# A token, convolution and feed-forward front end run over two batch halves, with expert matmuls split by columns

## The chip, the core and the metric

The kernel runs on one core of a Trainium2 chip. The metric is the device time of one execution in microseconds. A core has TensorE (PE, matmuls; PEld is its weight load), VectorE (DVE), ScalarE (ACT) and GpSimd (POOL), which run their own instruction lists and wait for each other by semaphores; SyncE (SP) and others start DMA transfers.

## What is computed

64 sequences of 200 tokens go through three blocks, everything in float32. The reference, cut to what matters:

```python
x = item_emb[input_ids] + pos_emb[None]          # 64 x 200 x 64
x = layernorm(x)
for l in range(2):                               # the token block
    f = rfft(x, axis=1)
    y = irfft(f * w[l], n=200, axis=1)           # a circular convolution along the sequence
    x = layernorm(y + x)
    h = gelu(x @ d1[l] + b1) @ d2[l] + b2        # 64 -> 256 -> 64
    x = layernorm(h + x)
h = x + attention(layernorm(x))                  # 8 heads, sigmoid scores
h = h + experts(layernorm(h))                    # 8 experts 64 -> 256 -> 64, best two of each token
```

## The kernel before

**Layout.** A sequence is cut into two halves of S = 100 positions; position is the partition. There are 128 tiles (sequence times half), each 100 x 64 values; tensor X (XC in another view) holds the normalized tiles, Z those ahead of a normalization. A group is GT = 8 tiles, so there are 16 groups, and NC = 400 columns hold the transposed tiles of one.

**Tokens.** POOL fetches embedding rows with 100 indirect DMAs, one per tile row of Z (L286). One gather fills 128 partitions: 100 tiles arrive as they are used, and the partitions from 100 on hold the last 28 tiles turned by 90 degrees (`TAIL`, `TURN`). VectorE takes them in eight steps (`STEPS`: five of 16 tiles, then 8, 8, 4): add the position rows POS, centre (L375, L377), and after a square on ScalarE (L313) `scale`, a chain of small Newton instructions (L392 to L399) and two products (L401 for the turned rows, L403 for the others). The turned rows are transposed back by TensorE in two parts (L357, L355) and copied by VectorE and ScalarE (L209). Between the steps VectorE prepares the filters, the attention weights and the expert weights (L436 to L475).

**Convolution.** The circular convolution is a matmul per channel with a Toeplitz tile T of 100 x 200, made by a DMA of 312.5 KB for CH = 4 channels from a filter in DRAM (`load_filter`, four buffers). A step `conv` has 4 channels with two matmuls each over all 128 tiles, and there are 16 steps per layer:

```python
nc.tensor.matmul(yp, T[b][:, c, 0:S], xh, start=True, stop=False)
last = nc.tensor.matmul(yp, T[b][:, c, S:], swap, start=False, stop=True)
```

A float32 matmul shows as two records in the trace. VectorE stores each step's PSUM tile to Z with a bias (`store`, L519).

**Feed-forward.** Each group is centred, squared (ACT), gets its root from POOL (L645, L647), is scaled, transposed (L668), multiplied up (L678) with an affine (L627) ahead and four gelus (L636) behind, multiplied down (L687), gets its residual (L581), is transposed back (L696) and normalized again; POOL writes it to X (L652). Layer 0 runs all 16 groups, layer 1 only AHEAD = 2; attention takes the other 14 along. Tokens, convolution and feed-forward are separate program blocks with a barrier between them, so nothing of one overlaps the next.

**Attention** (L1107 is the matmul of its helper `halves`, which splits every matmul of 128 output rows into two of 64).

**Experts.** A group's `transpose_in` (L784), `logits` (L1499, L1500), `transpose_weights` (L1508) and `transpose_out` (L1539) lie between the 8 experts' steps. A step has four `up` pairs (L1516, L1517: 128 output rows, float16 high and low parts), then `down`: two matmuls m_PW of 64 rows (L1526) and four m_PY of 64 rows (L1532). ScalarE applies gelu (L1474), VectorE multiplies by the routing weight (L1370, L1375), POOL accumulates (L1436).

The order on each engine is the order in which the code writes it.

Of the kernel before, what the change touches and what calls it, by code (L numbers as in the profile page):

```python
# [5 lines left out]
F32 = mybir.dt.float32  # L6
# [17 lines left out]
GT = 8  # L24
# [58 lines left out]
def build(nc, x, emb, pos, ln0_w, ln0_b, cw, fln_w, fln_b, d1_w, d1_b, d2_w, d2_b, iln_w, iln_b,  # L83
# [16 lines left out]
    with ctx:  # L100
# [48 lines left out]
        with ExitStack() as st:  # L149
            IDX = sb(st, "IDX", [P, S], I32)  # L150
            POS = sb(st, "POS", [P, S, HID])
# [23 lines left out]
            AP_ = pb(st, "AP_", [P, HEADS, HID])  # L175
            BP_ = pb(st, "BP_", [P, HEADS, HID])
            PB = pb(st, "PB", [P, 512])
            B1P = PB[:, 0:2 * EXPERTS].rearrange("p (e c) -> p e c", c=2)
            MXT = PB[0:4, 128:128 + P]
            MXB = PB[:, 256:260]  # L180
            with ExitStack() as early:
                KP = pb(early, "KP", [HID, LAYERS, 512])
                TP = pb(early, "TP", [HID, 3, HEADS, HID])
            TURN = pb(st, "TURN", [HID, HID, 32])
            LOADS = {}
# [3 lines left out]
            AT_ONCE = 4  # L189
            MAX_AT = 3  # L190
            NSTEPS = len(STEPS)
            EARLY = 4
            assert STEPS[EARLY][0] == HID
            ROOTS = 3
            NEWTON = 3 + 3 * ROOTS
            SUM, CEN = ([sb(st, f"n_{n}{i}", shape) for i in range(2)] for n, shape in
                        (("SUM", [P, NT]), ("CEN", [P, NT, HID])))
            SQ = [Z[:, S:S + NT, :], sb(st, "n_SQ1", [P, NT, HID])[:]]
            SS, RS, RT = (sb(st, f"n_{n}", [P, NT]) for n in ("SS", "RS", "RT"))

            block = st.enter_context(nc.Block())

            QH = HID // 4
            rows = slice(P - 32, P)

            def turn_out(copy, part, q):

                own, src = ((slice(0, HID), slice(0, HID)), (slice(HID, S), slice(0, S - HID)))[part]
                copy(XC[own, S // 2:, q * QH:(q + 1) * QH, :],  # L209
                     TURN[src, q * QH:(q + 1) * QH, 4:].rearrange("s h (b u) -> s b h u", u=2)  # L210
                     ).then_inc(sem(f"turn_copied{q % 2}"), 1)

            @block.sync
            def _(sp):
                small = sem("small_loads")
                n = 0
                with nc.allow_non_contiguous_dma(reason="small parameters"):
                    ids = x.rearrange("b (u s) -> (b u) s", u=2)
                    sp.dma_start(IDX[0:S, :], ids[0:S, :].rearrange("t s -> s t")).then_inc(sem("ids_loaded"), 16)
                    sp.dma_start(IDX[S:P, :], ids[S:TILES, :]).then_inc(sem("ids_loaded"), 16)  # L220
                    sp.dma_start(POS2[:], pos.rearrange("(u s) h -> s u h", u=2)).then_inc(sem("pos_loaded"), 16)
                    for u in range(2):
                        sp.dma_start(POS[S + u:P:2, :, :], pos[u * S:(u + 1) * S, :].partition_broadcast((P - S) // 2)
                                     ).then_inc(sem("turn_pos_loaded"), 16)
# [49 lines left out]
                for g in range(NBUF):  # L274
                    load_filter(sp, 0, g)
# [4 lines left out]
            @block.gpsimd  # L280
            def _(pool):
                pool.wait_ge(sem("ids_loaded"), 32)


                for t in range(S):
                    nc.gpsimd.indirect_dma_start(  # L286
                        Z[:, t, :], None, emb, bass.IndirectOffsetOnAxis(ap=IDX[:, t:t + 1], axis=0)
                    ).then_inc(sem(f"gathered{t // GT}"), 16)
            @block.scalar
            def _(act):  # L290

# [4 lines left out]

                act.wait_ge(sem("pos_loaded"), 16)
                for t, n in STEPS:
                    nc.scalar.copy(POS[0:S, t:t + n, :].rearrange("s (b u) h -> s b u h", u=2),
                                   POS2[:].unsqueeze(1).broadcast_to([S, n // 2, 2, HID])).then_inc(sem("pos_filled"), 1)  # L300

# [8 lines left out]
                for g in range(NSTEPS):  # L310
                    act.wait_ge(sem("n_cen"), g + 1)
                    n = STEPS[g][1]
                    nc.scalar.activation(SQ[g % 2][:, 0:n], CEN[g % 2][:, 0:n], ACT.Square,  # L313
                                         scale=HID ** -0.5).then_inc(sem("n_sq"), 1)
                    if g == EARLY + 1:
                        turn_act(0)
                turn_act(1)

            @block.tensor
            def _(pe):  # L320
# [27 lines left out]
                for part, steps in enumerate((EARLY, NSTEPS)):  # L348
                    pe.wait_ge(sem("n_tail"), steps)
                    for q in range(4):  # L350
                        if part:
                            pe.wait_ge(sem(f"turn_copied{q % 2}"), q // 2 + 1)
                        for h in range(q * QH, (q + 1) * QH):
                            if part:
                                last = nc.tensor.transpose(TURN[0:S - HID, h, :], TAIL[:, h, :], EYE[rows, rows])  # L355
                            else:
                                last = nc.tensor.transpose(TURN[:, h, :], Z[rows, 0:HID, h], EYE[rows, rows])  # L357
                        last.then_inc(sem("turned"), 1)

            @block.vector  # L360
            def _(dve):
# [5 lines left out]
                def centre(g, b):  # L367
# [4 lines left out]
                    dve.wait_ge(sem("pos_filled"), g + 1)  # L372
                    nc.vector.tensor_tensor(xg, xg, POS[:, t:t + n, :], ALU.add).then_inc(sem("pos_added"), 1)
                    dve.wait_ge(sem("pos_added"), g + 1)
                    nc.vector.reduce_sum(SUM[b][:, 0:n], xg, AX_X).then_inc(sem("n_sum"), 1)  # L375
                    dve.wait_ge(sem("n_sum"), g + 1)
                    nc.vector.scalar_tensor_tensor(CEN[b][:, 0:n], SUM[b][:, 0:n].unsqueeze(2).broadcast_to([P, n, HID]),  # L377
                                                   -1.0 / HID, xg, ALU.mult, ALU.add).then_inc(sem("n_cen"), 1)

                def scale(g, b):  # L380
# [10 lines left out]
                    ss, rs, rt = SS[:, 0:n], RS[:, 0:n], RT[:, 0:n]  # L391
                    chain(v.reduce_sum(ss, SQ[b][:, 0:n], AX_X))  # L392
# [3 lines left out]
                    for _ in range(ROOTS):  # L396
# [3 lines left out]
                    tail = Z[rows, t:t + n, :] if g < EARLY else TAIL[:, :, t - HID:t - HID + n].rearrange("p h t -> p t h")  # L400
                    v.tensor_tensor(tail, CEN[b][rows, 0:n], rs[rows].unsqueeze(2).broadcast_to([32, n, HID]),  # L401
                                    ALU.mult).then_inc(sem("n_tail"), 1)
                    v.tensor_tensor(XC[0:S, t // 2:(t + n) // 2, :, :].rearrange("p b h u -> p b u h"),  # L403
                                    CEN[b][0:S, 0:n].rearrange("p (b u) h -> p b u h", u=2),
                                    rs[0:S].rearrange("p (b u) -> p b u", u=2).unsqueeze(3).broadcast_to([S, n // 2, 2, HID]),
                                    ALU.mult).then_inc(sem("n_norm"), 1)

# [5 lines left out]
                def tokens(g):  # L413

                    at_once = g >= AT_ONCE
                    if g == AT_ONCE:
                        scale(g - 1, (g - 1) % 2)
                    centre(g, g % 2)
                    if at_once:
                        scale(g, g % 2)  # L420
                    elif g > 0:
                        scale(g - 1, (g - 1) % 2)
# [1191 lines left out]
```

## Time and profile before

| | |
|---|---|
| time, median of 3 runs | 1449.9 us (1448.33 to 1452.75) |
| the profiled execution | 1449.41 us, its span 1447.6 us |
| mean granted TensorE clock | 0.976 |
| PE, PEld busy | 1216.8 us (84%), 812.6 us (56%) |
| DVE, ACT, POOL busy | 970.2 us (67%), 895.4 us (62%), 569.1 us (39%) |
| DMA | 22.59 MB |

Busy time is the time in which an engine runs an instruction, over the whole span; it is an average over stages with different limits, so the rows below are taken by stage. A row by time gives start, duration, engine, line, operation, output<-input, and for matmuls rows*columns of the weights; "x8" merges eight. "[0.36 <-ACT ...]" is idle time ahead of it and what ended it. A mean duration of a matmul is its latency; the pitch between two starts is what it costs.

### The profile page before, as it was taken

The page shows a single profiled execution, that of the slowest core. Times are in us where ns is not written, and L with a number is a line of the kernel's source. Part 1 is how long each engine was busy: PE and PEld are TensorE (multiplying, and loading weights), DVE is VectorE, ACT ScalarE, POOL GpSimd, SP SyncE. Part 2 cuts the span into 40 slices and gives each one's busy share as a digit, 9 for nine tenths or more (in the row PEclk, how much of TensorE's full clock was granted, in tenths as well). Part 3 has the DMA queues.
Part 4 walks back from the last instruction along what each step waited for, and adds up shares of the span by engine and source line. Part 5 has one row for each costly group of instructions (what it writes and reads, how often), then busy time and mean ns, then how long its engine had stood idle before and what let it go on. Part 6 is the DMA issues. An engine that isn't in the chain of part 4 may idle for free. (4 is left out here: it accounts for less than half of the span.)

```text
span 1447.6 us, 34415 instructions
## 1 busy us (share of the span) xinstructions
PE 1216.8 (84%) x12899; PEld 812.6 (56%) x12899; DVE 970.2 (67%) x1822; ACT 895.4 (62%) x1534; POOL 569.1 (39%) x612
## 2 busy tenths in 40 slices
PE   0141479977499999999999999998999999999998
PEld 0141464455277777777777777785444444444443
DVE  0179658944566667676677666665777778778774
ACT  2010017722277777777777777775778777777775
POOL 5778017941112222222222221112655655654653
PEclk9999989988699999999999999998999999999999
DMA  4621130011000000000000000000000000000000
GB/s 53 126 63 20 35 112 1 0 55 53 1 2 2 2 0 0 0 0 0 0 0 0 0 0 0 1 2 1 7 7 7 12 6 6 11 6 6 11 6 12
DMA packets 52782, 22.59 MB, mean 16 GB/s; under 512 B 35060, under 2 KB 50842, under 8 KB 52698
## 3 DMA queue, kind: packets, MB, share of 16 engines
q1 hardware_dynamic: 49525, 18.53, 5.7%
q0 software_dynamic: 3200, 3.28, 1.3%
q8 instruction: 38, 0.62, 0.2%
q14 instruction: 19, 0.15, 0.0%
HBM read 18.37 MB, written 3.43 MB: 15 GB/s over the span
## 5 line engine op out<-in xcount | busy, mean ns | idle before, releaser
L1474 ACT ACTIVATE m_G<-m_PH,B1S,SC 128x400 f32<-128x400 f32 x512 | 309.7, 690 | 69.9 <-PE m_PH L1517 69.9
L1060 ACT ACTIVATE a_AT<-a_PS,SC 100x800 f32<-100x800 f32 x256 | 237.4, 928 | 27.7 <-PE a_PS L1107 23.7
L888 DVE TENSOR_TENSOR a_TS<-a_PTT,a_TS 64x400 f16<-64x400 f32 x256 | 146.4, 572 | 83.2 <-ACT a_TS L1039 78.4
L1107 PE MATMUL a_PS<-a_TS,a_H 128*64 128x200 f16 (+1 forms) x2048 | 199.1, 250 | 0.0
L1107 PE MATMUL a_PS<-a_TS,a_L 128*64 128x200 f16 (+1 forms) x2048 | 198.8, 249 | 0.0
L1195 PE MATMUL a_PO<-a_AT,a_U 100*64 100x200 f32 x2048 | 196.1, 332 | 0.0
L1532 PE MATMUL m_PY<-m_G,W2S 128*64 128x400 f32 x1024 | 194.6, 502 | 0.0
L1039 ACT CAST a_TS<-a_PTT 64x400 f16<-64x400 f32 x256 | 124.3, 485 | 83.3 <-PE a_PTT L1107 79.1
L1516 PE MATMUL m_PH<-m_H,W1S 128*128 128x400 f16 x512 | 172.5, 337 | 0.0
L1436 POOL TENSOR_TENSOR m_ACC<-m_ACC,m_YW 128x400 f32<-128x400 f32 x112 | 116.7, 1042 | 142.0 <-DVE m_YW L1375 142.0
L1517 PE MATMUL m_PH<-m_L,W1S 128*128 128x400 f16 x512 | 171.8, 336 | 0.0
L987 POOL TENSOR_TENSOR a_RS<-a_SS,EPS_L 100x4 f32<-100x4 f32 x32 | 6.5, 202 | 410.2 <-DVE a_SS L864 410.2
L1195 PEld LDWEIGHTS a_PO<-a_AT,a_U 100*64 100x64 f32 x2048 | 144.4, 137 | 16.0
L880 DVE COPY a_U<-a_PU 100x512 f32<-100x512 f32 x128 | 88.3, 690 | 74.0 <-PE a_PU L1107 72.8
L1107 PEld LDWEIGHTS a_PS<-a_TS,a_L 128*64 128x64 f16 (+1 forms) x2048 | 120.7, 104 | 17.5 <-issue 6.2
L1107 PEld LDWEIGHTS a_PS<-a_TS,a_H 128*64 128x64 f16 (+1 forms) x2048 | 120.6, 104 | 16.3 <-issue 5.2
L286 POOL DMA_INDIRECT Z<-in_L_tok_item_emb_dram,IDX x100 | 107.9, 1079 | 39.9 <-issue 30.2
L1375 DVE SCALAR_TENSOR_TENSOR m_YW<-m_PY,B2S,m_WBS 128x400 f32<-128x400 f32 x128 | 81.1, 634 | 54.1 <-PE m_PY L1532 48.4
L1532 PEld LDWEIGHTS m_PY<-m_G,W2S 128*64 128x64 f32 x1024 | 72.2, 137 | 54.2 <-issue 50.5
L1370 DVE COPY m_WBS<-m_PW 128x400 f32<-128x400 f32 x128 | 73.1, 571 | 30.3 <-PE m_PW L1526 25.4
L1516 PEld LDWEIGHTS m_PH<-m_H,W1S 128*128 128x128 f16 x512 | 50.5, 99 | 70.2 <-ACT m_G L1474 42.5
L621 ACT ACTIVATE f_SQ<-f_CEN 100x512 f32<-100x512 f32 x36 | 21.2, 623 | 90.9 <-DVE f_CEN L560 90.9
(227 smaller groups left out, 2305.7 us busy)
## 6 DMA issues: line engine op xcount, KB each, us to landing
T<-kernels_dram SPq DMA_DIRECT2D x32, 312.5 KB
out_dram<-m_OUT SPq DMA_DIRECT2D x16, 200.0 KB
Z<-in_L_tok_item_emb_dram,IDX POOLq DMA_INDIRECT x100, 3.3
W1N<-in_L_ffn_W_dram SPq DMA_DIRECT2D x2, 512.0 KB
POS<-in_L_tok_pos_emb_dram SPq DMA_DIRECT2D x2, 350.0 KB
W1R<-in_L_ffn_W_dram SPq DMA_DIRECT2D x1, 512.0 KB
W2S<-in_L_ffn_W_dram SPq DMA_DIRECT2D x1, 512.0 KB
D1Z<-in_L_tok_d_w_dram SPq DMA_DIRECT2D x2, 128.0 KB
```

The lines of the kernel that those rows point to most:

```text
L286: nc.gpsimd.indirect_dma_start(Z[:, t, :], None, emb, bass.IndirectOffsetOnAxis(ap=IDX[:, t:t + 1], axis=0)).then_inc(sem(f"gathered{t // ...
L880: nc.vector.tensor_copy(U[b][:, i, :, :].rearrange("s h d -> s (h d)"), PU[0:S, :]).then_inc(sem("a_u_sb"), 1)
L888: nc.vector.tensor_tensor(ts[other, h % 2, :], PTT[own, 0:NC], ts[own, h % 2, :], ALU.subtract).then_inc(sem("a_tlow"), 1)
L1039: nc.scalar.copy(TS[h // 2 % 2][own, h % 2, :], PTT[own, 0:NC]).then_inc(sem("a_tcast"), 1)
L1060: nc.scalar.activation(AT[k][:], PS[k % 2][0:S, :, 0:NC], ACT.Tanh, scale=SC[0:S, 0:1]).then_inc(sem("a_tanh"), 1)
L1107: last = nc.tensor.matmul(out[lo:hi], w[:, lo:hi], x, **flags)
L1195: last = nc.tensor.matmul(PO[bb * HID:(bb + 1) * HID, 0:SEQ], U[b][:, 2 * bb + jc, h, :], AT[h % 4][:, bb, jc * SEQ:(jc + 1) * SEQ], start ...
L1436: nc.gpsimd.tensor_tensor(ACC[b][:], ACC[b][:], YW[e % 2][:], ALU.add).then_inc(sem("m_acc"), 1)
L1474: nc.scalar.activation(G[e % 2][:, k, c, :], PH[i][:, 0:NC], ACT.Gelu, bias=B1S[:, e, c:c + 1], scale=SC[:, 2:3]).then_inc(sem("m_gelu"), 1)
L1516: nc.tensor.matmul(PH[i][:, 0:NC], w, EH2[b][:, k, :], start=True, stop=False)
L1517: nc.tensor.matmul(PH[i][:, 0:NC], w, EL2[b][:, k, :], start=False, stop=True).then_inc(sem("m_h"), 1)
L1532: last = nc.tensor.matmul(PY[k * HID:(k + 1) * HID, 0:NC], W2S[:, e, c, :], G[e % 2][:, k, c, :], start=(c == 0), stop=(c == 1))
```

## The change

- *Gathers.* ScalarE's queue loads positions straight into Z, ScalarE copies the rest there, and POOL's gathers add onto them (`compute_op=ALU.add`). VectorE's position add goes. The index load is split in three.
- *Tokens.* Centring works in place; the second product covers all 128 partitions, and ScalarE copies the turned rows (`token_tail`). Centre and scale of one step follow each other.
- *Blocks.* Tokens, both convolutions and the feed-forward of 18 groups (16 of layer 0, 2 of layer 1) become one block without barriers. Iterations k = 0 to 22 each take stages of several groups (`steps_of`, a stage with lag j works on group k - j).
- *Convolution.* It runs over 32 sequences at a time (64 columns), 16 steps per half and layer, 64 in all, each with its own filter load. Steps 0 to 15 come after token step 3; 16 to 31 in iterations 4 to 7; 32 to 47 in 12 to 15; 48 to 63 in iteration 19. Two PSUM banks of 8 channels replace four of 4.
- *Feed-forward.* Three PSUM banks for up instead of four, one for down instead of two.
- *Experts.* `up`, `logits`, `transpose_in` and `transpose_out` go through `column_halves`: two matmuls of 64 output rows (or 64 and 36); the transposes become plain matmuls with the unit matrix.

```diff
@@ gathers and tokens
-                    sp.dma_start(IDX[0:S, :], ids[0:S, :].rearrange("t s -> s t")).then_inc(sem("ids_loaded"), 16)
...
+                    sp.dma_start(IDX[0:S, 0:NT], ids[0:NT, :].rearrange("t s -> s t")).then_inc(sem("ids_loaded"), 16)
+                    sp.dma_start(IDX[0:S, NT:], ids[NT:S, :].rearrange("t s -> s t")).then_inc(sem("all_ids_loaded"), 16)
...
+                    nc.gpsimd.indirect_dma_start(
+                        Z[:, t, :], None, emb, bass.IndirectOffsetOnAxis(ap=IDX[:, t:t + 1], axis=0), compute_op=ALU.add
+                    ).then_inc(sem(f"gathered{t // GT}"), 16)
...
-                    nc.vector.tensor_tensor(xg, xg, POS[:, t:t + n, :], ALU.add).then_inc(sem("pos_added"), 1)
...
-                    v.tensor_tensor(tail, CEN[b][rows, 0:n], rs[rows].unsqueeze(2).broadcast_to([32, n, HID]),
-                                    ALU.mult).then_inc(sem("n_tail"), 1)
@@ scalar
+                for k in range(ALL + LAGMAX):
+                    steps_of(k, [(lambda g, b: square(0, g, b), 0), (affine, 1), (gelu, 1), (lambda g, b: square(1, g, b), 3)])
+                    if 1 <= k <= 3:
+                        token_square(EARLY + k)
+                        token_tail(EARLY + k)
+                    if k == 4:
+                        turn_act(1)
@@ tensor
+                def conv(m):
+
+                    half = m // CSTEPS % 2
+                    j = m // 2
+                    pe.wait_ge(sem(f"filter_loaded{m % NBUF}"), 16 * (m // NBUF + 1))
+                    if m % 2 == 0:
+                        if j >= 2 and j not in (8, 9):
+                            pe.wait_ge(sem("conv_out"), j - 1)
...
+                    for c in range(CH):
+                        h = m % CSTEPS * CH + c
+                        xh = XC[0:S, half * (BATCH // 2):(half + 1) * (BATCH // 2), h, :]
+                        yp = YP[j % 2][:, m % 2 * CH + c, :]
+                        nc.tensor.matmul(yp, T[m % NBUF][:, c, 0:S], xh, start=True, stop=False)
+                        last = nc.tensor.matmul(yp, T[m % NBUF][:, c, S:], xh[:, :, ::-1], start=False, stop=True)
+                    last.then_inc(sem("conv_mm"), 1)
...
+                pe.wait_ge(sem("prepared_all"), 1)
+                pe.wait_ge(sem("n_norm"), EARLY)
+                for m in range(CSTEPS):
+                    conv(m)
+                pe.wait_ge(sem("n_tail"), EARLY)
+                turn(0)
+                for k in range(ALL + LAGMAX):
+                    steps_of(k, [(transpose_in, 1), (transpose_out, 3), (up, 1), (down, 2)])
+                    if k == 4:
+                        pe.wait_ge(sem("n_tail"), NSTEPS)
+                        turn(1)
+                    if 4 <= k < 8:
+                        for m in range(CSTEPS + 4 * (k - 4), CSTEPS + 4 * (k - 3)):
+                            conv(m)
+                    if 12 <= k < 16:
+                        if k == 12:
+                            pe.wait_ge(sem("f_norm1"), GROUPS // 2)
+                        for m in range(2 * CSTEPS + 4 * (k - 12), 2 * CSTEPS + 4 * (k - 11)):
+                            conv(m)
+                    if k == 19:
+                        pe.wait_ge(sem("f_norm1"), GROUPS)
+                        for m in range(3 * CSTEPS, 4 * CSTEPS):
+                            conv(m)
@@ vector
+                token(3)
+
+                for j in range(8):
+                    store(j)
+                turn_dve(0)
+                dve.wait_ge(sem("turned"), 4)
+                token(EARLY)
+                for k in range(ALL + LAGMAX):
+                    if k in (8, 16):
+                        j = 2 * k - 2 if k == 8 else 2 * k - 10
+                        store(j)
+                        store(j + 1)
+                    steps_of(k, [(centre_in, 0), (scale_in, 1), (residual, 3), (lambda g, b: squares(0, g, b), 0),
+                                 (lambda g, b: squares(1, g, b), 4), (centre_out, 3), (affine_out, 5)])
+                    if 1 <= k <= 3:
+                        token(EARLY + k)
...
+                    if k == 19:
+                        for j in range(24, 32):
+                            store(j)
@@ experts
+        def column_halves(out, w, x, m, **flags):
+
+            for lo in range(0, m, HID):
+                hi = min(lo + HID, m)
+                last = nc.tensor.matmul(out[lo:hi], w[:, lo:hi], x, **flags)
+            return last
...
-                    nc.tensor.matmul(PH[i][:, 0:NC], w, EH2[b][:, k, :], start=True, stop=False)
-                    nc.tensor.matmul(PH[i][:, 0:NC], w, EL2[b][:, k, :], start=False, stop=True).then_inc(sem("m_h"), 1)
+                    column_halves(PH[i][:, 0:NC], w, EH2[b][:, k, :], P, start=True, stop=False)
+                    column_halves(PH[i][:, 0:NC], w, EL2[b][:, k, :], P, start=False, stop=True).then_inc(sem("m_h"), 1)
```

How the order moves on VectorE, at the end of the tokens. Before, the last token step is followed by a copy of turned rows, two branches into the next block, and the stores of the first convolution:

```order
L401 TENSOR_TENSOR m_XN<-n_CEN,n_RS 32x4x64
L403 TENSOR_TENSOR X<-n_CEN,n_RS 100x2x2x64
L209 COPY X<-TURN 36x14x32 x2
L149 UNCONDITIONAL_BRANCH
L515 UNCONDITIONAL_BRANCH
L519 TENSOR_TENSOR Z<-YP_0,CBIAS 100x4x128
L519 TENSOR_TENSOR Z<-YP_1,CBIAS 100x4x128
```

After, the product of token step 3 is followed by the eight stores of the first burst, and only then by token step 4:

```order
L583 TENSOR_TENSOR X<-Z,n_RS 128x8x2x64
L601 TENSOR_TENSOR Z<-YP,CBIAS 100x8x64 x8
L227 COPY X<-YP 64x14x32 x2
L558 TENSOR_REDUCE n_SUM<-Z 128x16
L560 SCALAR_TENSOR_TENSOR Z<-n_SUM,Z 128x1024
L575 TENSOR_REDUCE n_SS<-Z 128x16
```

The stores moved ahead of four of the eight token steps.

On ScalarE, the token squares (n_SQ or Z, written by turns). Before, they follow each other, with the copies of turned rows between them and no other work:

```order
L313 ACTIVATE Z<-n_CEN 128x1024
L313 ACTIVATE n_SQ<-n_CEN 128x1024
L313 ACTIVATE Z<-n_CEN 128x1024
L313 ACTIVATE n_SQ<-n_CEN 128x512
L209 COPY X<-TURN 64x14x32 x2
L313 ACTIVATE Z<-n_CEN 128x512
L313 ACTIVATE n_SQ<-n_CEN 128x256
L209 COPY X<-TURN 36x14x32 x2
```

After, at iterations 1 and 2, a square of a token step stands behind a group's affine and its four gelus:

```order
L374 ACTIVATE f_MEM<-f_MEM 100x512 x2
L381 ACTIVATE f_XT<-f_PT,FB,FW 128x400
L391 ACT_TABLE_LOAD
L391 ACTIVATE f_G<-f_PH,D1B 128x400 x4
L361 ACTIVATE n_SQ<-Z 128x512
L370 COPY m_XN<-X 32x8x64
L374 ACTIVATE f_MEM<-f_MEM 100x512
L381 ACTIVATE f_XT<-f_PT,FB,FW 128x400
L391 ACTIVATE W1N<-f_PH,D1B 128x400 x4
L361 ACTIVATE Z<-Z 128x512
```

On TensorE, in the experts, round the transposes of the next group's input. Before:

```order
L1517 MATMUL m_PH<-m_L_0,W1S 128x400
L1526 MATMUL m_PW<-m_WT,SEL 64x400 x2
L1532 MATMUL m_PY<-m_G,W2S 64x400 x4
L784 MATMUL m_PT<-EYE,m_XN 128x100 x8
L1516 MATMUL m_PH<-m_H_0,W1S 128x400
L1517 MATMUL m_PH<-m_L_0,W1S 128x400
```

After, every row but the transposed routing weights is 64 rows wide:

```order
L819 MATMUL m_PH<-m_L_0,W1S 64x400 x2
L1573 MATMUL m_PW<-m_WT,SEL 64x400 x2
L1579 MATMUL m_PY<-m_G,W2S 64x400 x4
L819 MATMUL m_PT<-EYE,m_XN 64x100 x16
L819 MATMUL m_PH<-m_H_0,W1S 64x400 x2
L819 MATMUL m_PH<-m_L_0,W1S 64x400 x2
```

## Rows read from the trace of the kernel before

**Rows 1.** windows of the whole run: us, busy us and instructions by engine, granted clock, DMA

```profile
201.40:309.00 107.60, 86.04 (x384) 45.01 (x384) 82.40 (x128) 65.99 (x113) 79.98 (x80) 0.92 0.04 12
...
341.90:372.90 31.00, 13.25 (x48) 6.51 (x48) 14.69 (x22) 8.64 (x14) 8.16 (x8) 0.73 0.00 1
...
1001.00:1447.60 446.60, 433.15 (x2841) 199.64 (x2840) 335.44 (x700) 336.37 (x569) 238.01 (x264) 0.99 0.04 8
```

**Rows 2.** TensorE by time, a convolution in full swing: start, us, instruction

```profile
177.01 0.38 PE L509 MATMUL YP<-X,T 100*100 100x128 f32 x2
177.23 0.38 PE L510 MATMUL YP<-X,T 100*100 100x128 f32 x2
```

**Rows 3.** window with filter loads queued, columns as in rows 1

```profile
176.00:186.00 10.00, 10.00 (x93) 10.00 (x92) 5.58 (x6) 0.00 (x0) 0.00 (x0) 1.00 0.58 171
```

**Rows 4.** TensorE by time, feed-forward in full swing

```profile
230.94 1.56 PE L687 MATMUL f_PY<-f_G,D 128*64 128x400 f32 x8 [0.34 <-ACT f_G L636]
...
232.92 2.85 PE L678 MATMUL f_PH<-f_XT,D1Z 128*128 128x400 f32 x8
...
236.53 1.56 PE L687 MATMUL f_PY<-f_G,D 128*64 128x400 f32 x8 [0.36 <-ACT f_G L636]
```

**Rows 5.** chain that ended last, expert stage: start, us, what

```profile
1187.89 0.28 PE m_PH L1516
...
1189.35 0.29 PE m_PW L1526 x2
...
1231.32 0.57 PE m_PT L1539 x4
...
1234.88 0.84 PE m_PT L784 x8
```

**Rows 6.** TensorE by time, attention, matmuls of equal half width

```profile
702.00 0.34 PE L1107 MATMUL a_PTT<-a_L,AS 128*64 128x400 f16 x2
702.17 0.25 PE L1107 MATMUL a_PS<-a_TS,a_H 128*64 128x200 f16 x2
...
706.95 0.91 PE L1107 MATMUL a_PU<-EYE,a_XN 100*64 100x100 f32 x16
707.68 0.26 PE L1107 MATMUL a_PS<-a_TS,a_H 128*64 128x200 f16 x2
```

**Rows 7.** costliest groups, the gathers: busy, mean ns, idle before

```profile
L286 POOL DMA_INDIRECT Z<-in_L_tok_item_emb_dram,IDX x100 | 107.9, 1079 | 39.9 <-issue 30.2
```

**Rows 8.** VectorE by time, the prepared weights

```profile
73.98 1.21 DVE L373 TENSOR_TENSOR Z<-Z,POS 128x1024 f32<-128x1024 f32 x1
...
104.92 0.15 DVE L461 TENSOR_SCALAR MX<-PB 128x4 f32<-128x4 f32 x1
...
115.72 1.23 DVE L373 TENSOR_TENSOR Z<-Z,POS 128x1024 f32<-128x1024 f32 x1
```

**Rows 9.** VectorE by time, one token step of 16 tiles

```profile
133.78 1.23 DVE L377 SCALAR_TENSOR_TENSOR n_CEN<-n_SUM,Z 128x1024 f32<-128x1024 f32 x1
136.13 1.22 DVE L392 TENSOR_REDUCE n_SS<-Z 128x16 f32<-128x1024 f32 x1 [1.12 <-ACT Z L313]
...
139.71 1.95 DVE L401 TENSOR_TENSOR m_XN<-n_CEN,n_RS 32x1024 f32<-32x1024 f32 x1
141.69 1.23 DVE L403 TENSOR_TENSOR X<-n_CEN,n_RS 100x1024 f32<-100x1024 f32 x1
```

**Rows 10.** TensorE by time, 128 weight columns with few moving ones

```profile
76.09 3.67 PE L333 MATMUL AP_<-WXT 64*128 64x64 f32 x16 [3.08 <-ACT WXT L305]
...
82.97 6.93 PE L340 MATMUL PB<-LB,W1R 64*128 64x1 f32 x32
```

**Rows 11.** TensorE and ScalarE by time, first up and gelus

```profile
209.61 4.49 PE L678 MATMUL f_PH<-f_XT,D1Z 128*128 128x400 f32 x8 [1.63 <-ACT f_XT L627]
...
213.47 1.27 ACT L636 ACTIVATE f_G<-f_PH,D1B 128x400 f32<-128x400 f32 x2 [0.19 <-PE f_PH L678]
```

**Rows 12.** groups by line, the logits: busy us, mean ns, idle before

```profile
L1499 PE MATMUL m_PT<-WRS,m_H 128*100 128x8 f16 x128 | 13.8, 190 | 1.8 <-PEq L794 1.8
```

More of the change, by code:

```diff
@@ new lines, in square, with affine @@
+                def square(i, g, b):
+                    act.wait_ge(sem(f"f_cen{i}"), g + 1)
+                    nc.scalar.activation(SQ[b][:, i], CEN[b][:, i], ACT.Square, scale=HID ** -0.5).then_inc(sem(f"f_sq{i}"), 1)
+                def affine(g, b):
+                    l = g // GROUPS
+                    act.wait_ge(sem("f_xt"), g + 1)
+                    if g >= 2:
+                        act.wait_ge(sem("f_r"), g - 1)
+                    nc.scalar.activation(XT[b][:], PT[:, 0:NC], ACT.Identity, bias=FB[:, l:l + 1],
+                                         scale=FW[:, l:l + 1]).then_inc(sem("f_xt_sb"), 1)
@@ new lines, in gelu @@
+                def gelu(g, b):
+                    l = g // GROUPS
+                    if g >= 2:
+                        act.wait_ge(sem("f_y"), g - 1)
+                    for i in range(4):
+                        par, c = divmod(i, 2)
+                        act.wait_ge(sem("f_h"), 4 * g + i + 1)
+                        nc.scalar.activation(G[b][:, par, c, :], PH[(4 * g + i) % 3][:, 0:NC], ACT.Gelu,
+                                             bias=D1B[:, l, c:c + 1]).then_inc(sem("f_gelu"), 1)
@@ L354, in _, with turn @@
+                def turn(part):
+                    for q in range(4):
+                        r = 4 * part + q
+                        if r == 0:
+                            pe.wait_ge(sem("conv_out"), 8)
+                        if r >= 2:
+                            pe.wait_ge(sem(f"turn_copied{r % 2}"), r // 2)
+                        for i in range(QH):
+                            h = q * QH + i
                             if part:
-                                last = nc.tensor.transpose(TURN[0:S - HID, h, :], TAIL[:, h, :], EYE[rows, rows])
+                                last = nc.tensor.transpose(TURN[q % 2][0:S - HID, i, :], TAIL[:, h, :], EYE[rows, rows])
@@ new lines, in down @@
+                def down(g, b):
+                    l = g // GROUPS
+                    pe.wait_ge(sem("f_gelu"), 4 * g + 4)
+                    if g:
+                        pe.wait_ge(sem("f_r"), g)
+                    for c in range(2):
+                        for par in range(2):
+                            last = nc.tensor.matmul(PY[par * HID:(par + 1) * HID, 0:NC], D2[:, l, c, :],
+                                                    G[b][:, par, c, :], start=(c == 0), stop=(c == 1))
+                    last.then_inc(sem("f_y"), 1)
@@ L457, in _ @@
                 nc.vector.tensor_scalar(MDIAG[:], EYE[0:4, 0:4], MROW[:], None, ALU.mult).then_inc(sem("max_diag"), 1)
-                for g in range(2, MAX_AT):
-                    tokens(g)
+                token(2)
                 dve.wait_ge(sem("max_all"), 1)
@@ L1538, in transpose_out @@
                     for p in range(GT // 2):
[L1539 removed]
+                        last = column_halves(PT[0][:, p * P:(p + 1) * P], ACC[b][:, p * S:(p + 1) * S], EYE[:], S,
+                                             start=True, stop=True)
                     last.then_inc(sem("m_ot"), 1)
```

487 lines of the change are left out of this document (213 added, 274 removed).

## The prediction

> **What bounds the kernel now.** I read the stage windows first [rows 1]: attention (372.9 to 1001 us) is not edited, so the change can act on the 373 us ahead of it and on the 447 us of experts behind it. Ahead of it stand, one after the other, tokens on VectorE to 168 us, a convolution of 33 us, feed-forward to 309 us, a second convolution of 33 us, and 31 us for only two groups of the second layer, at a granted clock of 0.73: after idle stretches TensorE spends part of its time on the lower of its two clock levels (1.2 against 2.4 GHz). The convolution is TensorE's: two matmul records start every 0.22 us [rows 2]. Its filters move at 171 GB/s with loads queued [rows 3]: 320,000 bytes (312.5 KB) take 1.8 to 1.9 us, hardly less than the 1.76 us of its 16 records. A feed-forward group takes 5.6 us, and TensorE fills it except for 0.36 us [rows 4]. In the experts TensorE is busy 433 of 447 us [rows 1], and the chain runs through it; there each change between full-width and half-width matmuls shows as 0.10 us: a first m_PH of 0.28 and an m_PW of 0.29 [rows 5], where 400 columns of attention's equal-width matmuls cost 0.17 [rows 6].
>
> **The change, part by part.** *Gathers.* A gather costs POOL 1.48 us with its issue gap [rows 7]. The adding form is not in the trace. Nothing excludes a gain of nothing; I take the same 1.48, from the only row of that engine. The start moves from 10 to about 7 us. Token step 3 needs gather 63 by 118 us, so (118-7-4)/64 = 1.67 us per gather is the point from which it shows.
>
> *Tokens.* VectorE starts on the prepared filters at 68.4 us as before and reaches 74.0 [rows 8]. Removed per step of 16 tiles: the position add and the strided tail copy (1.2 us each). Left: centre 2.5, ScalarE's square 1.1 in which VectorE now waits (steps are no longer overlapped), scale 4.8: 8.3 us, or 5.7 and 4.0 for the short steps [rows 9], scaled by size. Walk: scale(0) and centre(1) to 81.3; the bias matmuls on TensorE end only at 89.9 [rows 10]; maxima 3.6; scale(1) 4.8; 0.5; token 2 8.3; casts 10.8 (104.92 to 115.72 [rows 8]); token 3 8.3: **126.3 us**, when the first half-batch convolution may start. It was 168.
>
> *Convolution by halves.* The number of matmuls doubles at 64 columns. Lower bound: half of a record, 0.055 us. Upper bound: a weight load and its matmul in series, 0.085+0.053. Nearest rows: 128 weight columns with 64 moving ones start every 0.229 us, with one moving column every 0.217, at the lower clock [rows 10]. So loading sets the pace, and it goes with the weight columns: 100/128 of 0.229, halved for the higher clock, is 0.09 us. A step of 4 channels is 16 records, 1.44 us, and there are 64 steps: 92 us where there were 56. The filters are read twice too, one load of 1.8 us per step. Where 16 steps run in one burst, four are preloaded and the other twelve go by the loads: 1.44+1.8+12x1.8+1.44 = 26.3 us, 27.7 for the cold first one. Where 4 steps stand in an iteration, all are preloaded: 5.8 us.
>
> *What queues behind.* VectorE's order puts the eight stores of the first burst ahead of token 4, so it sits idle through most of it: burst to 154.0, store 1.1, turning 3.5 (TensorE transposes, VectorE and ScalarE copy), token 4 8.3, first group's centre 2.7: 169.6. In iterations 1 to 3, ScalarE's order has affine and four gelus ahead of the token's square. Cold, they end 5.1 us after the up matmul starts (209.61 to 214.7, [rows 11]). Iteration 1: centre 1.3, wait for POOL's root 0.7, scale 0.7, squares 0.7, token centre 1.4; from the scale on, transposes 0.9, affine 0.8 and 5.1 run beside it, and then square 0.6 and scale 3.6: 13.9 us. The next two, 13.2 and 13.4 by the same sum, with residual and output centre in the third. Iteration 4 up to its convolution: 3.3 to the transposes, 4.6 up, 1.6 down, 4 turning: 13.9. Convolution starts at 224.0.
>
> *Steady iterations.* TensorE alone 5.2 plus 5.8: 11.0 with a convolution, 5.6 without [rows 4]; one bank for down and three for up add waits on the residual that the 0.36 us now idle covers. Iterations 8 and 16 start with a store that waits for the last convolution: 8.4 each. So 5.8+3x11+8.4+3x5.6+4x11+8.4+2x5.6 = 127.6: 351.6 us. In iteration 19 the last scale_out comes 5.3 us in (squares, root 2.0, product 1.2), then the burst 26.3, a store 1.1 and the tail of group 17 (residual, transpose, centre, square, two times three products) 8.1: **392.4 us** against 372.7, **+19.7**.
>
> *Experts.* Removed: 14 of 16 changes of width per group (two stay round the transposed weights) at 0.10: -1.4 us. Added: input transposes become full matmuls. Four tiles took 0.73 in that form [rows 6], so eight 1.46 against 0.75, the chain's 0.84 less its switch [rows 5]: +0.7. Output transposes +0.4 by the same rule. Logits: twice the records of 8 columns. Their 16 matmuls now span some 0.8 us a group (13.8 us in 16 groups [rows 12]), so the price lies between nothing and 0.8; I take 0.1, since halves run side by side in [rows 6]. At the transposed weights VectorE's chain was 0.2 late already, and TensorE's gain there turns into waiting: +0.2. Sum 0.0 per group, bounds -0.2 and +0.8, times 16: **-4 to +12 us, taken as 0**.
>
> The Trainium skill, TensorEngine Tiling, Gotcha 2, holds that column tiling excludes fast weight loading, which speaks against the halves: m_PH would pay for slower loads. The trace does not bear it out as a cost: f16 pairs of 400 columns started 0.17 us apart in attention.
>
> Sum against the profiled run's own 1449.4 us (span 1447.6): 1449.4+19.7+0 = **1469 us**. The median shown is 1449.9, 0.5 higher.
>
> **Rivals.** *Half the batch costs half (ends on the other side).* If loading weights hides completely, a step takes 0.88 us instead of 1.44. For it: at 100x128 the load is fully hidden. Against: [rows 10]. In the 32 interleaved steps it gives -18, in the bursts, still held by the filters, -2: 1449, no change. If the filters too came in 0.88 us, bursts shrink by 12 and 10 more: about 1429. It decides at a record of 0.075 us in the interleaved part (-8) together with a load under 1.3 us; [rows 3] speaks against the latter. In the Trainium skill, TensorE: Matmul & The Clock Gate, "Back-to-back issue gap", a warm gap is N/2.4 ns plus 2.5, which knows only the moving columns and is this rival. Chances 0.12 for 1449, 0.06 for 1429.
>
> *Slow adding gathers.* At 2.0 us each, token 3 starts at 139 instead of 118: +21, 1490. Nothing in the trace speaks for or against. 0.09.
>
> *Experts dearer.* Logits at full price: +12, 1481. 0.08.
>
> *Front chain shorter.* If TensorE keeps its higher clock between iterations 1 and 4, up and gelu take 2.7 instead of 5.1, four times: -10, 1459. 0.10.
>
> **How the numbers follow.** The forecast has 0.55 and its own range is 1455 to 1486 (0.08 to 0.10 us per record, loads 1.7 to 2.0). 1442 to 1494 takes in the rivals but the cheapest and the tail of the slow gathers. A measurement tells 0.3% (4.4 us) from no change. Faster takes the 1429 case, part of the 1449 one and the forecast's tail: 0.12; no change 0.13; slower 0.75.
>
> **What would show it.** Right: conv records every 0.09 us warm; VectorE idle some 20 us between about 126 and 155; iterations 1 to 3 near 13 us; no 31 us stage; attention's first reduce near 393; m_PH pairs 0.17 apart without a step at the change to m_PW, input transposes 1.46 us, group period 27.2. Wrong: records at 0.06, filters landing faster than 1.5 us, gathers above 1.67 us, or an expert period that moves by more than 0.5 us.

## The result: slower by 6.7%, and where the time lies

The changed kernel takes 1546.34 us (median of 4 runs, 1543.58 to 1547.63) against 1449.34; the ratio is 1.0666 (95% interval 1.0651 to 1.0681). The forecast was 1469 us, range 1442 to 1494. The profiled execution has a span of 1545.8 us. The mean granted clock can't be compared between runs here: two executions of the changed kernel have 0.908 and 0.912 and two have 0.956 and 0.957, at the same times. What counts is the clock of a stretch together with its pitch.

I walked its trace along the steps of the prediction, from one mark to the next. A burst ends with its last matmul record; spans are 1.8 us shorter than times, so the 1467 of this table is the forecast of 1469:

| step | forecast, us | measured, us | difference |
|---|---|---|---|
| start to the first convolution | 126.3 | 149.2 | +22.9 |
| first burst of 16 steps | 27.7 | 42.9 | +15.2 |
| to the interleaved convolution (iterations 0 to 4) | 70.0 | 71.9 | +1.9 |
| to the second burst (iterations 4 to 19) | 132.9 | 146.8 | +13.9 |
| second burst | 26.3 | 41.5 | +15.2 |
| to the start of attention | 9.2 | 15.2 | +6.0 |
| attention and experts | 1074.6 | 1078.3 | +3.7 |
| sum | 1467.0 | 1545.8 | +78.8 |

The two bursts and the experts as windows (columns as in [rows 1]):

```profile
149.17:192.07 42.90, 42.90 (x256) 42.71 (x256) 7.14 (x7) 1.87 (x1) 35.89 (x24) 0.50 0.58 129
410.79:452.28 41.49, 41.49 (x256) 41.30 (x256) 7.13 (x7) 0.00 (x0) 0.00 (x0) 0.52 0.31 93
...
1093.20:1545.80 452.60, 432.19 (x4672) 278.57 (x4667) 339.76 (x714) 338.45 (x573) 238.49 (x264) 0.99 0.04 8
```

In both bursts TensorE is busy all the time, at a granted clock of 0.50 and 0.52: the lower of its two levels. The filters moved at 129 and 93 GB/s, less than the 171 of [rows 3], so it wasn't they that set the pace. TensorE by time at both starts, and at a place among the feed-forward groups (two records to a row):

```profile
149.17 0.57 PE L466 MATMUL YP<-X,T 100*100 100x64 f32 x2 [49.95 <-issue]
149.53 0.54 PE L467 MATMUL YP<-X,T 100*100 100x64 f32 x2
149.87 0.54 PE L466 MATMUL YP<-X,T 100*100 100x64 f32 x2
...
280.12 0.34 PE L466 MATMUL YP<-X,T 100*100 100x64 f32 x2
280.30 0.34 PE L467 MATMUL YP<-X,T 100*100 100x64 f32 x2
...
412.08 0.34 PE L467 MATMUL YP<-X,T 100*100 100x64 f32 x2
412.25 0.36 PE L466 MATMUL YP<-X,T 100*100 100x64 f32 x2
412.43 0.51 PE L467 MATMUL YP<-X,T 100*100 100x64 f32 x2
412.75 0.54 PE L466 MATMUL YP<-X,T 100*100 100x64 f32 x2
```

Between feed-forward groups two records start every 0.175 us, 0.088 each, as forecast. In the first burst they start every 0.333 us, from its first record to its last. The second burst begins at the higher level and has lost it 1.6 us later, with no gap between its matmuls.

The front end starts late for another reason. The gathers, from the costliest groups (answers to [rows 7]), and VectorE by time ahead of token steps 2 and 3:

```profile
L319 POOL DMA_INDIRECT Z<-in_L_tok_item_emb_dram,IDX x100 | 164.1, 1641 | 42.3 <-issue 30.2
```

```profile
108.63 1.22 DVE L558 TENSOR_REDUCE n_SUM<-Z 128x16 f32<-128x1024 f32 x1 [10.05 <-DMA Z<-in_L_tok_item_emb_dram,IDX]
...
140.50 1.22 DVE L558 TENSOR_REDUCE n_SUM<-Z 128x16 f32<-128x1024 f32 x1 [12.24 <-DMA Z<-in_L_tok_item_emb_dram,IDX]
```

A gather costs GpSimd 1.64 us busy where it was 1.08. From the first to the last, at 12.6 and 204.9 us, one starts every 1.94 us, where it was 1.39 (10.2 to 147.3). VectorE waits 10 and 12 us for them; token step 3 starts at 140.5 us, where the forecast had 118. The gathers also start late, as the first one adds onto position rows that ScalarE copies: GpSimd by time,

```profile
12.61 1.76 POOL L319 DMA_INDIRECT Z<-in_L_tok_item_emb_dram,IDX  x1 [12.16 <-ACT Z L396]
```

The forecast had about 7 us for this start. In b_tokens below, which splits the index load but has no such copy to wait for, the first gather starts at 4.1 us.

Iterations 1 to 4 went as worked out. TensorE by time, the transposes of groups 0 to 3:

```profile
211.73 0.93 PE L490 MATMUL f_PT<-EYE,f_XN 100*128 100x100 f32 x4 [14.81 <-DVE f_XN L632]
...
225.37 0.93 PE L490 MATMUL f_PT<-EYE,f_XN 100*128 100x100 f32 x4 [6.79 <-DVE f_XN L632]
...
239.01 0.93 PE L490 MATMUL f_PT<-EYE,f_XN 100*128 100x100 f32 x4 [5.29 <-DVE f_XN L632]
...
252.39 0.93 PE L490 MATMUL f_PT<-EYE,f_XN 100*128 100x100 f32 x4 [5.03 <-DVE f_XN L632]
```

They are 13.6, 13.6 and 13.4 us apart. The 13.9 us behind them have three parts. The first interleaved piece runs for the most part at the lower clock (9.4 us, the others 5.9). Where an iteration begins with a store (8 and 16), TensorE stands still for 3 us and then works at the lower level, so that iterations 7 and 8, and 15 and 16, take 22.6 and 22.7 us instead of 19.4:

```profile
311.47 0.93 PE L490 MATMUL f_PT<-EYE,f_XN 100*128 100x100 f32 x4 [3.15 <-DVE f_XN L632]
...
313.18 4.77 PE L500 MATMUL f_PH<-f_XT,D1Z 128*128 128x400 f32 x8
...
320.95 2.96 PE L500 MATMUL f_PH<-f_XT,D1Z 128*128 128x400 f32 x8
```

The rest, some 4 us, is spread over the other iterations; one without a convolution takes 5.97 us where the sum had 5.6:

```profile
325.33 0.56 PE L490 MATMUL f_PT<-EYE,f_XN 100*128 100x100 f32 x4
326.14 0.64 PE L519 MATMUL f_PR<-EYE,BN 128*100 128x128 f32 x4 [0.24 <-DVE BN L642]
...
331.30 0.56 PE L490 MATMUL f_PT<-EYE,f_XN 100*128 100x100 f32 x4
```

The wait for the residual is 0.24 us of it, and a gap of 0.13 stands ahead of the up matmuls; together they come to the 0.36 us of idle time that a group had before [rows 4]. So the surplus lies in TensorE's own matmuls in their new order; what makes them longer was not traced.

At the end of the block VectorE waits at the jump into attention, where before it waited 0.30 us; the row names TensorE's sequencer. I did not find the cause.

```profile
467.51 0.42 DVE L904 TENSOR_REDUCE a_SUM<-X 100x4 f32<-100x256 f32 x1 [4.74 <-PEq L149]
```

### The profile page after: what moved, and what is told of

The parts are those of the page before. It is cut to its first block and busy times, and to the rows that moved or that the text cites. A ratio compares the mean times of both kernels' runs of the same rounds, so it can differ in the third digit from the quotient of the medians.

```text
span 1545.8 us, 38962 instructions
## 1 busy us (share of the span) xinstructions
PE 1298.5 (84%) x15267; PEld 967.6 (63%) x15267; DVE 950.8 (62%) x1806; ACT 909.2 (59%) x1542; POOL 621.0 (40%) x612
## 5 line engine op out<-in xcount | busy, mean ns | idle before, releaser
L319 POOL DMA_INDIRECT Z<-in_L_tok_item_emb_dram,IDX x100 | 164.1, 1641 | 42.3 <-issue 30.2
L819 PE MATMUL m_PH<-m_H,W1S 128*64 128x400 f16 x1024 | 178.9, 337 | 0.0
L819 PE MATMUL m_PH<-m_L,W1S 128*64 128x400 f16 x1024 | 178.1, 336 | 0.0
L466 PE MATMUL YP<-X,T 100*100 100x64 f32 x512 | 113.5, 313 | 52.2 <-issue 50.0
L466 PEld LDWEIGHTS YP<-X,T 100*100 100x100 f32 x512 | 92.0, 230 | 57.4 <-issue 55.2
L467 PE MATMUL YP<-X,T 100*100 100x64 f32 x512 | 113.2, 312 | 0.0
L1579 PEld LDWEIGHTS m_PY<-m_G,W2S 128*64 128x64 f32 x1024 | 78.4, 137 | 51.2 <-issue 41.8
```

The lines of the kernel that those rows point to most:

```text
L319: nc.gpsimd.indirect_dma_start(Z[:, t, :], None, emb, bass.IndirectOffsetOnAxis(ap=IDX[:, t:t + 1], axis=0), compute_op=ALU.add).then_inc( ...
L466: nc.tensor.matmul(yp, T[m % NBUF][:, c, 0:S], xh, start=True, stop=False)
L467: last = nc.tensor.matmul(yp, T[m % NBUF][:, c, S:], xh[:, :, ::-1], start=False, stop=True)
L819: last = nc.tensor.matmul(out[lo:hi], w[:, lo:hi], x, **flags)
L1579: last = nc.tensor.matmul(PY[k * HID:(k + 1) * HID, 0:NC], W2S[:, e, c, :], G[e % 2][:, k, c, :], start=(c == 0), stop=(c == 1))
```

## Experiments

Times are medians, each with its ratio to the kernel before, run on the same chip. Differences between runs in us go across chips, on which the kernel before took 1449.36, 1449.13 and 1448.77 us.

**a_copy: gathers that overwrite.** Positions are missing from its output.

```diff
-                        Z[:, t, :], None, emb, bass.IndirectOffsetOnAxis(ap=IDX[:, t:t + 1], axis=0), compute_op=ALU.add
+                        Z[:, t, :], None, emb, bass.IndirectOffsetOnAxis(ap=IDX[:, t:t + 1], axis=0)
```

> The changed kernel with gathers that overwrite Z instead of adding onto it. It leaves out the position rows of the tokens, so its output lacks them; nothing else differs. Theory 1, the adding form costs GpSimd 1.54 us instead of 0.94 us of issue time, and VectorE waited for gathers in token steps 2 and 3: gathers start every 1.25 to 1.4 us, the first convolution starts near 126 us instead of 149.2, and everything behind it moves by the same 23 us: 1523 us. Theory 2, GpSimd is slow because of what runs beside it and not because of the adding: gathers stay at 1.9 us each and the time stays at 1546.

Measured: 1524.16 us, 1.0508 (1.0492 to 1.0524), 22.2 less than the changed kernel. The group of the gathers, the queue that GpSimd's DMAs use (packets, MB, share of 16 engines), and the first record of the convolution:

```profile
L319 POOL DMA_INDIRECT Z<-in_L_tok_item_emb_dram,IDX x100 | 103.8, 1038 | 42.6 <-issue 30.2
...
q0 software_dynamic: 3200, 3.28, 1.2%
```

```profile
127.38 0.56 PE L466 MATMUL YP<-X,T 100*100 100x64 f32 x2 [26.88 <-issue]
```

The same row of the changed kernel, for the same bytes:

```profile
q0 software_dynamic: 14400, 3.28, 2.5%
```

The adding form is the whole difference: 1.64 against 1.04 us a gather (1.34 from start to start), and 144 packets instead of 32. The convolution starts at 127.4 us, and the forecast said 126.3. Theory 2 falls.

The first burst of this run shows why the clock of a window has to be read with the pitch:

```profile
127.38:170.28 42.90, 42.90 (x256) 42.71 (x256) 7.14 (x7) 1.87 (x1) 14.89 (x16) 1.00 0.44 125
```

It prints 1.00, yet two records start every 0.333 us and the burst takes 42.9 us, just as in the changed kernel at 0.50. The earliest clock reading in this trace lies behind the burst, at 194.6 us, and a window ahead of the first reading shows 1.00.

**a_wide: bursts with 128 moving columns.** The same 64 columns are moved twice; the second copy isn't used.

```diff
+                            shape = [S, 2, BATCH // 2, 2]
+                            yp = YW[m % 2][:, c, :]
+                            nc.tensor.matmul(yp, T[m % NBUF][:, c, 0:S], xh.unsqueeze(1).broadcast_to(shape),
+                                             start=True, stop=False)
```

> The changed kernel, but in the two bursts of 16 convolution steps each matmul moves its 64 columns twice (128 moving columns, the second copy unused; 4 channels to a bank). Theory 1, the bursts ran at the lower clock (43 us each) because of the narrow matmuls: with 128 columns TensorE is granted its higher clock within some 7 us as in the convolution before, two records start every 0.22 us, and a burst takes 29 to 32 us: 1546 - 2 x 12 = 1522 us. Theory 2, the bursts were at the lower clock because of what stood ahead of them (50 us of idle time, or a new kind of work): they stay there, two records start every 0.43 us, a burst takes 55 us and the time is 1569 us.

Measured: 1527.87 us, 1.0534 (1.0518 to 1.0551), 18.5 less. The bursts as windows:

```profile
147.36:178.06 30.70, 30.70 (x256) 30.49 (x256) 9.00 (x15) 1.88 (x1) 25.83 (x17) 1.00 0.67 166
406.47:436.55 30.08, 30.08 (x256) 29.87 (x256) 9.01 (x15) 0.00 (x0) 0.00 (x0) 0.94 0.44 129
```

Twice the columns through TensorE in 12.2 and 11.4 us less. The first burst starts at the lower level here as well, after the same long idle time (its 1.00 is again that of a window that begins ahead of the first clock reading); its pitch falls from 0.21 to 0.11 us a record after 5 us:

```profile
151.29 0.63 PE L474 MATMUL YP<-X,T 100*100 100x128 f32 x2
151.72 0.58 PE L472 MATMUL YP<-X,T 100*100 100x128 f32 x2
152.14 0.38 PE L474 MATMUL YP<-X,T 100*100 100x128 f32 x2
152.36 0.38 PE L472 MATMUL YP<-X,T 100*100 100x128 f32 x2
```

So what stood ahead of the burst isn't the cause: theory 2 falls, and a burst takes the 29 to 32 us expected. The total fell by 18.5 and not by 23.6: the first burst ended 14.0 us earlier, but the second began only 4.3 us earlier. GpSimd computes the roots of the feed-forward groups behind its gathers, and the last of these starts at 202.98 us, so that group 0 waits. GpSimd by time:

```profile
202.98 1.55 POOL L320 DMA_INDIRECT Z<-in_L_tok_item_emb_dram,IDX  x1 [0.30 <-issue]
204.05 0.81 POOL L326 TENSOR_TENSOR f_RS<-f_SS,EPS_T 100x8 f32<-100x8 f32 x1
```

**b_conv64: the kernel before, convolutions of 64 columns.**

```diff
-                            nc.tensor.matmul(yp, T[b][:, c, 0:S], xh, start=True, stop=False)
-                            last = nc.tensor.matmul(yp, T[b][:, c, S:], swap, start=False, stop=True)
+                            for r in range(2):
+                                a, z = r * BATCH // 2, (r + 1) * BATCH // 2
+                                yr = yp[:, 2 * a:2 * z]
+                                nc.tensor.matmul(yr, T[b][:, c, 0:S], xh[:, a:z], start=True, stop=False)
+                                last = nc.tensor.matmul(yr, T[b][:, c, S:], swap[:, a:z], start=False, stop=True)
```

> The kernel before with each convolution matmul cut into two of 64 moving columns; filters, stores, token and feed-forward stages stay. 512 records of 64 columns per layer. Theory 1, a long run of such matmuls falls to the lower clock also here, where 128 columns ran at the higher one: 512 x 0.167 = 85 us per layer instead of 33, and 1449 + 2 x 52 = 1554 us. Theory 2, the lower clock belonged to the place in the changed kernel and not to the shape: 512 x 0.0875 = 45 us per layer, 1449 + 2 x 12 = 1473 us. My forecast on record took 0.09 us a record for granted, which is theory 2.

Measured: 1558.11 us, 1.0745 (1.0728 to 1.0761). The two convolutions as windows, in this run and then in the kernel before:

```profile
169.58:255.14 85.56, 85.56 (x512) 85.37 (x512) 15.46 (x15) 0.00 (x0) 0.00 (x0) 1.00 0.15 46
364.33:449.89 85.56, 85.56 (x512) 85.38 (x512) 15.45 (x15) 0.00 (x0) 0.00 (x0) 0.50 0.15 46
...
168.37:200.08 31.71, 31.71 (x256) 31.49 (x256) 15.60 (x15) 0.00 (x0) 0.00 (x0) 1.00 0.41 122
309.05:340.58 31.53, 31.53 (x256) 31.17 (x256) 15.61 (x15) 0.00 (x0) 0.00 (x0) 0.90 0.40 123
```

The second convolution takes 85.6 us instead of 31.5, at 0.50 throughout, with TensorE and its weight load busy without a gap. The first takes 85.6 us too, a record every 0.167 us like the second (its 1.00 is ahead of the trace's first clock reading). The two stages make 107.9 of the 108.8 us. Filter loads, PSUM banks and stores are those of the kernel before, so none of these made the difference. By the Trainium skill, TensorE: Matmul & The Clock Gate, "HAM oscillation — how this bites in real kernels", what costs the higher clock is idle gaps of TensorE. By that rule this run would have stood near the 1473 us of theory 2. The trace disagrees: no gap, and the lower clock for 85 us. The second burst of the changed kernel disagrees too, which had the higher level and lost it with no gap.

**b_halves: the kernel before, experts split by columns** (up, logits, both transposes through the helper `column_halves`, as in the change).

> The kernel before with the expert matmuls split by columns as in the changed kernel (up, logits, both transposes) and nothing else. Theory 1, the experts are worth in time what the two traces show behind the attention (452.6 us after, 450.4 before): 1451.5 us, group period 27.6 instead of 27.3. Theory 2, that difference comes from elsewhere (the clock after the longer front) and the split is worth nothing, as my forecast put it: 1449.4 us, period 27.3.

Measured: 1452.20 us, 1.0020 (1.0011 to 1.0029), 2.8 us more. What TensorE waited for from 1100 to 1400 us, eleven groups (total, times, longest); before there was one such wait, of 0.2 us:

```profile
PE m_PT L1516 <- DVE m_WP L1372: 3.6, 11, 0.3
PE m_PW L1534 <- DVE m_YW L1383: 3.4, 12, 0.3
```

The chain that ended last shows why (start, us, what; answers to [rows 5]). From the logits on, at 1239.4 us, it goes through VectorE's routing, `m_LOG` to `m_WP`, and only then back to TensorE:

```profile
1231.26 0.87 PE m_PT L780 x16
...
1235.00 1.53 PE m_PT L780 x32
1236.54 1.36 PE m_PH L780 x16
1237.89 0.17 PE m_PW L1534 x2
1238.06 1.36 PE m_PY L1540 x8
...
1240.06 0.22 DVE m_LOG L1342
...
1252.08 0.23 DVE m_WP L1372
...
1252.36 0.53 PE m_PT L1516 x8
```

A step got shorter, from 3.09 to 2.86 us (first m_PH to first m_PH), but half of the steps stand beside the routing chain of 12.9 us, where TensorE's gain only becomes a wait; in the other half the full transposes (1.53 and 0.87 us, forecast 1.46 and 0.97) cost more than the steps gain.

**b_up_log: only up and logits split.** `transpose_in` and `transpose_out` stay as before.

> The kernel before with only up and logits split by columns; both transposes stay as they were. Theory 1: with everything split, a group of experts was a half of TensorE (transposes and four steps, ahead of the logits) and a half of VectorE's routing chain (12.9 us, from the logits to the routing weights), so only what TensorE saves ahead of the logits counts. The whole transposes take 0.84 and 0.57 there instead of 1.53 and 0.87, less two more changes of width at 0.10: 0.8 us a group, period 26.75, 1452.2 - 12.6 = 1439.6 us. Theory 2, VectorE's chain or ScalarE's gelus bound the whole group: no better than all split, 1449 to 1452 us.

Measured: 1442.88 us, 0.9955 (0.9941 to 0.9968). From the first to the last group's routing the period is 26.71 us ((1398.2 - 997.6)/15); in b_halves it was 27.30 and before 27.09. Against b_halves 0.59 us a group came back and 9.3 in all, where 0.8 and 12.6 were expected: the period is as expected (26.75), the time 3.3 us above the 1439.6. The same waits of TensorE are there (3.6 and 3.4 us in eleven groups), so VectorE's half is unchanged and TensorE's half got shorter. Theory 1 holds.

**b_tokens: the kernel before with a shorter token stage and plain gathers.** Index load in three parts; one product over 128 partitions, turned rows copied by ScalarE; token step 1 early.

```diff
                 tokens(0)
+                tokens(1)
                 dve.wait_ge(sem("small_loads"), n_small)
...
-                    v.tensor_tensor(tail, CEN[b][rows, 0:n], rs[rows].unsqueeze(2).broadcast_to([32, n, HID]),
-                                    ALU.mult).then_inc(sem("n_tail"), 1)
```

> The kernel before with three things of the changed token stage and no adding gathers: the index load in three parts, one product over 128 partitions with the turned rows copied by ScalarE, and token step 1 with its squares moved ahead of the wait for the small loads. VectorE keeps the position add. Theory 1, VectorE was the last of the token stage: its chain loses 6 us of step 1 and 1.2 to 2 us in each of eight steps, until the gathers (last one near 146 us) bound it: convolution from 156 to 159 us instead of 168.4, 1438 to 1441 us. Theory 2, the gathers already set the end: within 3 us of 1449.

Measured: 1441.74 us, 0.9951 (0.9937 to 0.9964). The first convolution starts at 160.36 us instead of 168.37, and the time falls by 7.4 us. Both point to theory 1 and both miss its ranges by little: 156 to 159 us and 1438 to 1441 us were expected.

**b_best: both together.**

> The kernel before with the edits of the last two runs together (up and logits split by columns, shorter token stage). If theory 1 holds in both, the gains add: 1449.4 - 10 - 10 = about 1430 us; if either of them fails, 1439 us or more.

Measured: 1436.70 us, 0.9909 (0.9893 to 0.9924): the gains of the two runs, 7.4 and 6.3, would give 1435.5; the 1430 expected took 10 for each. It beats both kernels, the one before by 0.9%.

**a_copy_wide: both causes taken out of the changed kernel.**

> The changed kernel with both edits: gathers that overwrite (positions left out, as before) and bursts with 128 moving columns. Theory 1, the two causes are separate and add up: 1546.3 - 22.2 - 18.5 = 1505.6 us, the first convolution from 127 to 157 us. Theory 2, they share time (VectorE's later work fills what one of them frees): 1510 to 1524 us. Either way it stays above the kernel before, which says that the halves lose even without the two.

Measured: 1500.16 us, 1.0348 (1.0333 to 1.0364). That is 46.2 us less, more than the 40.7 of the two apart: with the gathers out of GpSimd's way early, a shorter first burst counts. Neither theory had that. The two causes make 60% of the 77 us between forecast and measurement.

**a_fix: tokens out of the iterations.** On a_copy_wide, VectorE does token steps 4 to 7 between the stores of the first burst.

```diff
                 for m in range(CSTEPS):
                     burst_store(m)
+                    if m % 4 == 1:
+                        token_centre(EARLY + m // 4)
+                    if m % 4 == 3:
+                        token_scale(EARLY + m // 4)
...
-                    if 1 <= k <= 3:
-                        token(EARLY + k)
```

> The kernel of the run a_copy_wide (positions left out), and on top of it the token steps 4 to 7 taken out of the feed-forward iterations 1 to 3 and done by VectorE and ScalarE between the stores of the first burst; both turnings follow the burst. Theory 1, the four iterations of 13.4 us each were the queue of VectorE and ScalarE behind the tokens: groups then follow each other every 5.6 to 8.3 us, the interleaved convolution starts 22 to 32 us earlier, 1468 to 1478 us. Theory 2, they were so long because TensorE ran them at the lower clock and waited for its own chain: less than 8 us come back, 1492 us or more. In both cases it stays above the kernel before (1449 us), since 512 records of 64 columns and the second burst are still there.

Measured: 1470.95 us, 1.0162 (1.0143 to 1.0180), 29.2 less than a_copy_wide. The transposes of groups 0 to 3:

```profile
179.84 0.93 PE L509 MATMUL f_PT<-EYE,f_XN 100*128 100x100 f32 x4 [5.65 <-DVE f_XN L657]
...
186.33 0.51 PE L509 MATMUL f_PT<-EYE,f_XN 100*128 100x100 f32 x4
...
192.65 0.56 PE L509 MATMUL f_PT<-EYE,f_XN 100*128 100x100 f32 x4
...
198.62 0.56 PE L509 MATMUL f_PT<-EYE,f_XN 100*128 100x100 f32 x4
```

They are 6 us apart instead of 13.4, and attention starts at 392.0 us instead of 423.0. Theory 1 holds. A part of the gain is the clock all the same: with the waits gone, the up matmuls take 2.95 us from iteration 2 on, where they took 5.0 in a_copy_wide. It is still 22 us slower than before, with the position rows left out.

## Why the prediction was wrong

*The direction* was right, the size not: +97 us where +19.7 was forecast.

*Convolution by halves, the bursts: this step failed.* It took a record of 0.09 us and said that the filter loads set a burst's pace, 26.3 and 27.7 us. The record was right at the higher clock (0.088 between feed-forward groups). What failed is the clock that went with it. The long runs of matmuls with 64 moving columns stayed at the lower level or fell to it (b_conv64: 85.6 us at 0.50, TensorE always busy), and TensorE set the pace at 0.167 us a record; those with 128 columns reached the higher one (a_wide: 30.7 and 30.1 us). The bursts took 42.9 and 41.5 us, +30.4 together. The prediction had put the lower level down to "idle stretches" alone, and no rival priced it. Whether it was the few columns moved or the larger share of weight loading that made the difference was not separated. The prediction put [rows 10] at the lower level, for which the trace of before has no clock reading; the changed kernel's trace bears it out, where the same bias matmuls (6.93 us for 32) stand in a stretch at 0.50.

*Gathers: this step failed too.* The pitch of 1.48 us was taken from the plain form, and misread: the 39.9 us of idle time in [rows 7] hold 9.7 ahead of the first gather, so that a plain one starts every 1.39 us. The adding one takes 1.94. The start at 7 us was off as well, since the wait for ScalarE's copy of the position rows, 12.6 us, was left out; at the slow pitch it makes 5.6 of the 22.9 us, at the plain pitch next to nothing, as a_copy shows, whose first gather starts at 12.9 us. The slow gather was priced as a rival, from 1.67 us on and at +21 for 2.0; a_copy gave back 22.2. Its chance of 0.09 was too low for an operation of which the trace showed nothing, and the rivals were treated as if only one could come true.

*Tokens and what queues behind: right apart from the gathers.* With plain gathers the first convolution starts at 127.4 (126.3), iterations 1 to 3 took 13.6, 13.6 and 13.4 (13.9, 13.2, 13.4). a_fix shows that these waits were the queue on VectorE and ScalarE.

*Steady iterations: too cheap by 13.9.* The residual's wait was covered, as said, but TensorE's own work was 0.4 us more than the 5.2 of an iteration. The stops at 8 and 16 and the first interleaved piece also cost the clock, which the sum left out.

*Experts: right in size, in part by luck.* 0 was forecast with bounds of -4 to +12, and +2.8 was measured alone; the period is 27.3 for the 27.2 forecast. But two terms missed and partly cancelled: the logits got cheaper by halves instead of dearer by 0.1, and what turned into waiting was the gain of half the steps and not 0.2.

*The jump into attention*: 4.74 us instead of 0.30, not foreseen and still open.

*Rivals.* "Half the batch costs half" is refuted: at the higher clock a record takes 0.088 us and not 0.055. The formula that the prediction names for it is, in that section of the Trainium skill, TensorE: Matmul & The Clock Gate, "Back-to-back issue gap", the gap of a matmul by itself, and in a stream with weight loads both set the spacing; the trace agrees with the latter. "Front chain shorter" did not come: the up matmuls of iterations 1 to 4 ran at the lower level (5.15 us for eight records).

## What to carry to other kernels

When a matmul is cut along its moving columns, ask not only what one costs but which clock a long run of them gets; here twice as many records cost 2.7 times the time with TensorE busy throughout, and moving the columns twice was faster than moving them once. A share of busy time near 100% doesn't say that the engine runs at its higher clock, and here a window's clock column didn't either: read the pitch. A step pulled out of a serial stage gains only what stands on the other side of the next wait; the expert split paid once the transposes, which stood in TensorE's own half of the group, were left alone.

## What was unexpected of the hardware

- 512 float32 records with 100 x 100 weights and 64 moving columns stayed at the lower clock for 85.6 us; 256 with 128 columns reached the higher one after 5 to 7 us.
- An adding gather moves its 32 KB in 144 packets instead of 32 and takes GpSimd 0.6 us more.
- Logits by halves, 32 records of 8 columns, all started within 0.47 us (1308.41 to 1308.88), where 16 full ones needed 0.72 (1211.41 to 1212.13): halves run side by side, and 64-row pairs of 400 columns keep their 0.17 us. By the Trainium skill, TensorEngine Tiling (Array Packing), Gotcha 2, column tiling excludes fast weight loading; no cost of that shows in these rows.
